# Six of eight score groups, their mask and their sums ahead of the previous window's tail

## The diff under test

Groups 0 to 5 of the scores, instead of 0 to 3, are emitted at the end of the iteration before; so are their mask and their row sums, now operations of their own. Groups 6 and 7 follow after A2, with a mask and sums of their own. In the first window of a supertile the six groups stand after the projections and ahead of A1, and their mask and sums after A2. The transposes of X move from bank u0 to u1, since u0 then holds partial sums.

```diff
         def post_X(gi):
...
-            u0bf = u0[:].bitcast(BF16)
+            u1bf = u1[:].bitcast(BF16)
...
-            tok = kb.group("pe", fns, waits=x2b_r.rd() + R["u0"].wr(), inc="pe")
+            tok = kb.group("pe", fns, waits=x2b_r.rd() + R["u1"].wr(), inc="pe")
...
+        def mask_part(wg, glo, ghi):
+            n = 2 * (ghi - glo)
+            view = ep[:].rearrange("p g (hhjt x) -> p (g hhjt) x",
+                                   x=128)[:, 1::2, :][:, 2 * glo:2 * ghi, :]
+            mw = []
+            for g in range(glo, ghi):
+                mw += R[f"ep{g}"].rd()
+            tok = kb.emit("ve", lambda e, v=view, n=n: e.tensor_tensor(
+                out=v, in0=v,
+                in1=m01[:].unsqueeze(1).broadcast_to([128, n, 128]),
+                op=ALU.mult),
+                waits=mw + R["m01"].rd(), inc="ve")
...
+        def sums_part(wg, glo, ghi):
+            first = (wg % WPS == 0)
+            fns = []
+            sw = R["u0"].wr() + R["ones"].rd()
+            for h in range(H):
+                g, hh = h % 8, h // 8
+                if not (glo <= g < ghi):
+                    continue
...
+                    fns.append(lambda e, g=g, r=reg, h=h, st=st_, sp=sp_:
+                               e.matmul(u0[:, h:h + 1], ep[:, g, r:r + 128],
+                                        ones_c[:], start=st, stop=sp))
...
             if att and wt_ == 0 and PHASE >= 2:
-                scores_half(gi, 0, 4)
+                scores_half(gi, 0, 6)
             if gi - 1 >= 0 and gi - 1 < NW and PHASE >= 4:
                 post_A1(gi - 1)
             if gi - 1 >= 0 and gi - 1 < NW and PHASE >= 4:
                 post_A2(gi - 1)
             if att and PHASE >= 2:
-                scores_half(gi, 4, 8)
+                scores_half(gi, 6, 8)
 
             if att and PHASE >= 3 and SUB >= 2:
-                ep_cur = ep[:].rearrange("p g (hhjt x) -> p (g hhjt) x",
-                                         x=128)[:, 1::2, :]
...
+                if wt_ == 0:
+                    mask_part(gi, 0, 6)
+                mask_part(gi, 6, 8)
...
             if att and PHASE >= 3:
...
+                if wt_ == 0:
+                    sums_part(gi, 0, 6)
+                sums_part(gi, 6, 8)
...
             if PHASE >= 2 and gi + 1 < NW and (gi + 1) % STW != 0:
-                scores_half(gi + 1, 0, 4)
+                scores_half(gi + 1, 0, 6)
+                if PHASE >= 3 and SUB >= 2:
+                    mask_part(gi + 1, 0, 6)
+                if PHASE >= 3:
+                    sums_part(gi + 1, 0, 6)
```

More of the change, by code:

```diff
@@ L408, in post_X @@
             fns = [(lambda e, c=c, pw=pw: e.transpose(
-                u0bf[0:128, c * 128:(c + 1) * 128],
+                u1bf[0:128, c * 128:(c + 1) * 128],
                 x2b[:, pw, c * 128:(c + 1) * 128], ident[:])) for c in range(NCH)]
-            tok = kb.group("pe", fns, waits=x2b_r.rd() + R["u0"].wr(), inc="pe")
+            tok = kb.group("pe", fns, waits=x2b_r.rd() + R["u1"].wr(), inc="pe")
             x2b_r.did_rd(tok)
-            R["u0"].did_wr(tok)
+            R["u1"].did_wr(tok)
             tok = kb.emit("ve", lambda e, pw=pw: e.tensor_copy(
-                out=x2fm[:, pw], in_=u0bf[0:128, 0:1024].rearrange(
+                out=x2fm[:, pw], in_=u1bf[0:128, 0:1024].rearrange(
                     "p (c f) -> p c f", c=NCH)),
-                waits=R["u0"].rd() + x2fm_r.wr(), inc="ve")
-            R["u0"].did_rd(tok)
+                waits=R["u1"].rd() + x2fm_r.wr(), inc="ve")
+            R["u1"].did_rd(tok)
             x2fm_r.did_wr(tok)
@@ L613, in cast_xb @@
             R["xfm"].did_wr(batch_end)
+        def mask_part(wg, glo, ghi):
[10 more added lines that the diff above has]
+                waits=mw + R["m01"].rd(), inc="ve")
+            for g in range(glo, ghi):
+                R[f"ep{g}"].did_wr(tok)
+        def sums_part(wg, glo, ghi):
[6 more added lines that the diff above has]
+                    continue
+                jts = [1] if first else [0, 1]
+                for jt in jts:
+                    reg = (2 * hh + jt) * 128
+                    st_ = (len(jts) == 1) or (jt == jts[0])
+                    sp_ = (len(jts) == 1) or (jt == jts[-1])
+                    fns.append(lambda e, g=g, r=reg, h=h, st=st_, sp=sp_:
+                               e.matmul(u0[:, h:h + 1], ep[:, g, r:r + 128],
+                                        ones_c[:], start=st, stop=sp))
+            for g in range(glo, ghi):
+                sw += R[f"ep{g}"].rd()
+            tok = kb.group("pe", fns, waits=sw, inc="pe")
+            R["u0"].did_wr(tok)
+            for g in range(glo, ghi):
+                R[f"ep{g}"].did_rd(tok)
         for gi in (range(NW + 2) if PHASE >= 1 else []):
```

## The computation

```python
q, k, v = x @ Wq + bq, x @ Wk + bk, x @ Wv + bv
# per head and window of 128: keys and values of this window and the one before
dots = einsum('bwie,bwje->bwij', bq, bk) * d ** (-0.5)
attn = softmax(where(causal | pad, -max, dots))
out = einsum('bwij,bwje->bwie', attn, bv) @ Wo + bo
x = layernorm(x + out)
x = layernorm(x + (x @ W.T + b) + (x @ V_r) @ C.T)
```

## The kernel as it stood

| | us |
|---|---|
| median of two runs (2476.17 and 2522.27) | 2499.22 |
| the profiled execution's own time | 2477.09 |
| its span, slowest core | 2475.6 |
| TensorE matmul busy | 1726.5 (70%) |
| ScalarE busy | 855.3 (35%) |
| VectorE busy | 796.9 (32%) |
| mean granted TensorE clock, all cores | 0.847 to 0.849 |
| chain that ended last: PE, DVE, ACT | 60%, 15%, 12% |

### One profiled run, no edit

One profiled execution on the slowest core, in us unless ns is written; L12 is line 12 of the kernel. 1 busy time (PEld: TensorE's weight loads), 2 busy tenths in 40 slices (PEclk: granted clock), 3 DMA queues, 4 the chain that ended last, 5 costly groups with the idle time before them and its releaser, 6 DMA issues.

```text
span 2475.6 us, 37529 instructions; the slowest of 8 cores (2469.5 to 2475.6 us)
## 1 busy us (share of the span) xinstructions
PE 1726.5 (70%) x12924; PEld 864.3 (35%) x12924; DVE 796.9 (32%) x1902; ACT 855.3 (35%) x1381; POOL 418.9 (17%) x297
## 2 busy tenths in 40 slices
PE   0117686877868686776868786776869686776865
PEld 0003343433334343333434333333434333333432
DVE  1111333433233333423333333423333343323332
ACT  2101424243342424344242424334242424334243
POOL 0010112112111212112021212111031211211121
PEclk9978697888979798888979798887979788897977
DMA  6521111102011111101111110101111110201000
GB/s 186 151 53 42 25 43 31 55 17 66 14 35 43 35 51 29 58 14 39 41 38 43 35 52 28 59 13 33 41 44 43 32 55 17 70 10 35 9 26 26
DMA packets 111295, 107.62 MB, mean 43 GB/s; under 512 B 89602, under 2 KB 89602, under 8 KB 111108
## 3 DMA queue, kind: packets, MB, share of 16 engines
q1 hardware_dynamic: 101892, 71.66, 10.4%
q0 software_dynamic: 9216, 33.56, 3.4%
HBM read 54.81 MB, written 33.55 MB: 36 GB/s over the span
## 4 chain that ended last, share of the span: by engine, by line
PE 60%; DVE 15%; ACT 12%; issue 5%; DMA 5%; SPq 2%; DVEq 1%; ACTq 0%; POOL 0%; POOLq 0%
PE p L647 16%; PE p L394 13%; PE p L488 12%; PE p L670 9%; ACT ep L735 7%; PE u L822 5%; DVE y L454 4%; DVE ep L756 3%; ACT aofm L544 3%; PE u L778 3%; DVE y L514 2%; DVE x2fm L414 2%; PE p L475 2%; SPq L605 2%; DVE aofm L383 1%
## 5 line engine op out<-in xcount | busy, mean ns | idle before, releaser
L394 PE MATMUL p<-wo,aofm 128*128 128x512 bf16 x1024 | 324.4, 487 | 189.6 <-DVE aofm L383 174.8
L735 ACT ACTIVATE ep<-ps 128x512 bf16<-128x512 f32 x496 | 296.2, 597 | 272.9 <-PE ps L714 207.3
L526 POOL DMA_DIRECT2D out<-outb x64 | 36.7, 573 | 1756.6 <-DVE aofm L383 1398.6
L488 PE MATMUL p<-wt,x2fm 128*128 128x512 bf16 x1024 | 301.6, 461 | 0.0
L544 ACT ACTIVATE aofm<-y 128x1024 bf16<-128x1024 f32 x128 | 135.2, 1057 | 478.3 <-DVE y L454 300.4
L680 ACT CAST v_sb<-p 128x512 bf16<-128x512 f32 x128 | 75.0, 586 | 622.9 <-PE p L670 622.9
L647 PE MATMUL p<-xfm,wq 128*128 128x512 bf16 x1024 | 228.1, 381 | 58.7 <-DMA xfm<-xb 38.0
L756 DVE TENSOR_TENSOR ep<-ep,m 128x2048 bf16<-128x2048 bf16 x64 | 80.9, 1265 | 558.1 <-ACT ep L735 533.8
L394 PEld LDWEIGHTS p<-wo,aofm 128*128 128x128 bf16 x1024 | 117.7, 119 | 376.0 <-issue 324.6
L647 PE MATMUL p<-xfm,wk 128*128 128x512 bf16 x1024 | 223.6, 379 | 0.0
L670 PE MATMUL p<-wv,xfm 128*128 128x512 bf16 x1024 | 223.6, 379 | 0.0
(11 more groups left out here) (81 smaller groups left out, 1675.0 us busy)
## 6 DMA issues: line engine op xcount, KB each, us to landing
x_sb<-x SPq DMA_DIRECT2D x16, 2048.0 KB, 9.1
out<-outb POOLq DMA_DIRECT2D x64, 512.0 KB, 3.2
xfm<-xb SPq DMA_TRANSPOSE x512, 2.3
y<-Wq SPq DMA_DIRECT2D x8, 512.0 KB, 4.3
y<-Wk SPq DMA_DIRECT2D x8, 512.0 KB, 4.2
y<-Wv SPq DMA_DIRECT2D x8, 512.0 KB, 4.4
y<-Wo SPq DMA_DIRECT2D x8, 512.0 KB, 4.7
y<-Wf SPq DMA_DIRECT2D x8, 512.0 KB, 4.7
```

The costliest lines, as they stand in the source:

```text
L394: fns = [(lambda e, ci=ci, b=bank, h=half: e.matmul(b[:], aofm[:, ci, :], wo[:, ci, h * 512:(h + 1) * 512], start=(ci == 0), stop=(ci == N ...
L488: fns = [(lambda e, ci=ci, b=bank, h=half, pw=pw: e.matmul(b[:], x2fm[:, pw, ci, :], wt[:, ci, h * 512:(h + 1) * 512], start=False, stop=( ...
L735: tok = kb.emit("ac", lambda e, b=bank, g=g: e.activation(ep[:, g, :], b[:], AF.Exp, scale=0.125), waits=bres.rd() + eres.wr(), inc="ac")
```

## Measured

The edit cost 14.5% of the run time.

The changed kernel takes 2844.51 us in the median of 11 runs, the kernel before 2495.29 us in the median of 10. The ratio is 1.145, with a 95% interval of 1.141 to 1.150: slower. The medians and single runs contain executions in which the cores of a die ran at a lower granted clock; ratio and profiles leave them out. The profiled executions compare directly: 2842.25 us against 2477.09 us, 365 us more.

What follows compares the result with a forecast made beforehand. Bound in three windows of four by a serial chain from layernorm through copies to output projection, not TensorE; 2477 + 288 (net +6.0 us in 48 windows) - 20 + 15 = 2760 us, range 2690 to 2830.

Steps and rivals of the forecast that it cites:

- The lengthening of the stretch: From the output's normalisation to the output projection: work put ahead of the transposes makes it end 9.0 us later.
- the amount given back behind the output projection: After the output projection: two exponentials fewer (1.4 us), smaller mask (0.9), 8 sums instead of 32 (0.65), 3.0 us in all.
- The other side, 2285 us: Early work hides under the layernorm, leaving only 3.0 us saved in each of 64 windows; faster by over 2%: chance 0.02.
- the mask at 0.95 us: Ahead of the transposes: the early mask over 12 of 16 blocks takes 0.95 us.
- transposes at 0.6 us each: Ahead of the output projection: two transpose groups at 0.6 us each, alternating with copies of 0.69 us each.
- the output projection at the lower clock, 15 us: The longer idle stretch ahead of the output projection may start it at the lower clock more often, +15 us.
- those windows were put at -20 us in all: 16 windows beginning with projections lose some 1.7 us for the fifth and sixth score group, gain 3.0: -20 us.
- The shared bank: Ahead of the output projection: both transpose groups use bank u1, so they alternate with their copies, 0.6 + 0.69 + 0.6 + 0.69 us.

## Review

### Why the prediction was right in its mechanism and too low by 82 us

**The main cause of the measured outcome.** Each engine works through its list in order, and the change appends to those lists six score groups with their exponentials, a mask and 24 sum matmuls ahead of the previous windows' transposes and copies, which are all that the output projection waits for. This happens in the 48 steady windows of 64, those whose scores begin in the iteration before; the other 16, the first of each supertile of four windows, begin with the projections of q, k and v. Before, that tail ran in the shadow of the layernorm: from the end of the output's normalisation to the output projection (the stretch, from here on) it took 0.50 us in the mean of the steady windows. After, it takes 11.12 us, because the copies stand behind the transposes, the transposes behind the sums, the sums behind the mask and the mask behind six exponentials. With mask and sums put back behind the output projection and nothing else altered, the kernel took 2576.8 us instead of 2842, and the stretch 6.13 us. With, in addition, four score groups early instead of six, it took 2459.8 us and the stretch 1.41 us; the kernel before takes 2477 us in its profiled execution. So the place of this work in the lists accounts for the whole loss of 365 us: 265 us for mask and sums, 117 us for the fifth and sixth score group. Those two groups use PSUM banks 0 and 1 a second time and so wait for the first two exponentials, which start only after the normalisation.

**What was forecast and held.** The forecast was slower with a chance of 0.95, for this very chain. The lengthening of the stretch was put at 9.0 us and the amount given back behind the output projection at 3.0 us; the traces have 10.6 and 2.90 us. The other side, 2285 us, needed the six groups' exponentials, mask and sums to hide under the layernorm; that none of them would was right too: the exponentials begin 0.15 us after the normalisation in the kernel before and 0.14 us after it in the changed one.

**The term that failed most: the mask at 0.95 us.** It was scaled from the old mask of 16 blocks, 1.27 us in the mean, to 12 blocks. That mask had run with GpSimd idle in the row's stretch: GpSimd's additions were over at 1404.95, and it began at 1409.74. In its new place the mask meets GpSimd's second addition (1457.54 to 1459.66), and it took 1.85 us (1458.62 to 1460.47). In a supertile's first window of the same execution, with GpSimd idle, the same mask takes 0.96 us:

```profile
1458.62 1.85 DVE L622 TENSOR_TENSOR ep<-ep,m 128x1536 bf16<-128x1536 bf16 x1 [5.96 <-ACT ep L773]
...
1530.93 0.96 DVE L622 TENSOR_TENSOR ep<-ep,m 128x1536 bf16<-128x1536 bf16 x1 [0.46 <-ACT ep L767]
```

With that addition made to start after the mask, the mask took 0.96 us in all windows, its busy time fell from 99.4 to 61.3 us, and the kernel took 2793.3 us. The term was 0.9 us short in most of the 48 windows and less in the others, 38 us in all.

This is the rule in the Trainium skill, "SBUF — State Buffer", section "Who interferes with whom": a VectorE instruction with two SBUF inputs contends with a GpSimd instruction that reads SBUF, and the shared ports are an exclusive lock. The trace agrees: the mask took 2.05, 1.85, 1.57 and 1.22 us where 1.23, 1.03, 0.76 and 0.41 us of the addition were left when it started, so it ended 0.82 us after the addition each time, 0.14 us less than it takes alone. The addition kept its 2.12 us.

**The second term: transposes at 0.6 us each.** The row had been read at 1395.14, 0.5 us behind the end of the linear layer (1394.64), with only score matmuls between. In the new place TensorE has been nearly idle, its granted clock in that stretch is 0.50, the 1.2 GHz level, and 8 transposes took 1.01 us; at a granted clock of 1.00 in the same execution they took 0.61 us. The windows view of the changed kernel shows it (us; busy time of PE, PEld, DVE, ACT, POOL; PEclk is the granted clock):

```profile
1449.40:1454.10 4.70, 0.52 (x16) 0.34 (x13) 1.54 (x7) 2.89 (x5) 0.00 (x0) 0.97 0.00 0
1454.10:1460.60 6.50, 1.17 (x8) 0.70 (x9) 1.85 (x1) 3.58 (x6) 4.82 (x3) 0.50 0.20 81
1460.60:1465.17 4.57, 2.67 (x40) 2.21 (x41) 1.39 (x2) 0.00 (x0) 0.00 (x0) 0.50 0.00 0
1465.17:1471.60 6.43, 6.43 (x19) 2.26 (x21) 0.00 (x0) 0.00 (x0) 0.00 (x0) 0.55 0.00 0
```

and the transposes of X in two places of that kernel, the second with C1 just ahead of it:

```profile
1461.26 1.01 PE L408 MATMUL u<-ident,x2b 128*128 128x128 bf16 x8
...
1483.40 0.61 PE L408 MATMUL u<-ident,x2b 128*128 128x128 bf16 x8
```

(Over the second row the granted clock is 1.00.) From the start of a transpose group to the start of its copy it is 1.12 us; with four score groups early, where the transposes for the output projection took 0.61 us, it was 0.72 us. That is 0.4 us twice per window, some 38 us in 48 windows; the busy time of both groups of transposes went from 79.9 to 116.8 us. That the clock is the cause rests on these rows; no run changed it alone. The Trainium skill, "TensorE: Matmul & The Clock Gate", Part 1, says that the default state of the clock is the throttled one and that activity releases it; the trace agrees, with 0.50 through the stretch and 1.00 in the row behind the linear layer.

**A term in the wrong windows: the output projection at the lower clock, 15 us.** In the steady windows it took 5.03 us against 4.97 us, nothing. The loss came in the cycles that lead to a supertile's first window, where the output projection went from 5.26 to 6.37 us and the linear layer from 4.42 to 4.80 us. Together with 2.0 us for the fifth and sixth score group behind the projections of q, k and v, this ate the 2.9 us given back there: those windows were put at -20 us in all and came out at +6 us. Each of the three runs that shortened the stretch by moving mask, sums or GpSimd's addition gave 1.35 to 1.43 us per such cycle back, 22 or 23 us in all, through these two stages. With a bank of its own for X only 0.16 us came back, with the stretch 1.10 us shorter; so this price hangs on what is done in the stretch, but not in proportion to its length, and what sets it was not tested further.

**The sum.** 2760 us forecast, plus 78 us for the steady windows' 1.62 us more (7.62 us against 6.0 us), of which the mask has 38 us and the transposes some 38 us, minus 15 us for the clock term that stayed out there, plus 26 us for the first windows gives 2849 us; the profiled execution took 2842 us. The range ended at 2830 us, since it allowed for no price that an operation gets only in its new place.

**The shared bank was seen rightly.** The forecast let the two groups of transposes alternate with their copies, since both use one PSUM bank: those of X, for the linear layer, and those for the output projection. With a bank of its own for X the kernel took 2785.1 us, 57 us less, and the stretch 10.02 instead of 11.12 us.

### What to carry to other kernels

Where engines work through their lists in order, work pulled ahead is paid in full by what now stands behind it. Look up which operation ends the next engine's wait, and place nothing that waits ahead of it; here the whole use of the split (mask and sums hidden, 2.9 us less behind the output projection) was to be had without the early place. When an operation moves, read its price anew: who else is on its ports there, and at which clock it runs there.

### What the runs showed of the hardware that had not been expected

- A VectorE multiplication of 128x1536 bf16 from SBUF took 0.96 us alone and 1.85 us when it started 1.08 us into a GpSimd f32 addition of 2.12 us; the GpSimd operation kept its 2.12 us. The other way round, in the run with four score groups early, a GpSimd cast of 128x1024 (1.04 us alone) took 1.83 us when it started 0.03 us after that multiplication, which kept its 0.96 us. The wait is in the duration of the row, not in the idle time before it.
- 8 transposes of 128x128 bf16 took 1.01 us at a granted clock of 0.50 and 0.61 us at 1.00.
- Moving one GpSimd addition by 2.19 us, with no other engine waiting for it, made the kernel 49 us faster, 11 us more than the mask's own 38 us (99.4 to 61.3 us of its busy time). The output projection and the linear layer behind a shorter stretch were faster in the cycles that lead to a supertile's first window (6.37 to 5.39 us and 4.80 to 4.27 us), and the output projection slower in the others (5.03 to 5.25 us).
